# Fetching a share of the edges' source rows with indirect transfers in a four-layer graph network on one Trainium2 core

## The chip, the cores and the metric

The kernel runs on one core of one Trainium2 chip (trn2). The metric is the device time of one execution in microseconds. Three executions of the kernel before took 2534.22, 2536.92 and 2537.17 us; the median, 2536.92 us, is the time to compare with.

## The reference

A graph has 3125 nodes with 128 features and 103125 directed edges, sorted by destination node. Four graph layers follow each other, each with a residual and a layer norm. The first three (SAGE, gated, GCN) use the adjacency matrix. The fourth is a stack of three attention layers, and only these are touched by the change:

```python
h = h_in @ W
alpha = leaky_relu((h @ a_src)[src] + (h @ a_dst)[dst] + eattr @ We @ a_e, 0.2)
ea = exp(alpha - segment_max(alpha, dst)[dst])
coef = ea / segment_sum(ea, dst)[dst]
out = segment_sum(h[src] * coef[:, None], dst) + b
```

So each attention layer ends in a weighted sum: for every edge, the row `h[src]` (80 values, and a 1 for the denominator) is scaled by the edge's coefficient and added to the row of its destination.

## The kernel before, in words

The edges are padded to 816 chunks of 128 (one edge a partition); four chunks make a **quad**, and there are 204 quads. As the edges are sorted by destination, a quad's destinations lie in a window of 20 neighbouring nodes (`REG`), of which each chunk takes 8 (`WIN`). A source node has a low part (its place among 128) and a high part (one of 25 tiles, `NT`).

**Each attention layer** (the loop `for l, (din, _) in enumerate(LAYERS)`) has one block in which every engine has its own program:

- TensorE makes `h` of all nodes (L1486), ScalarE copies it to `nodes` (L1444), GpSimd scatters 25 small columns to DRAM with indirect transfers (L1234) and clears the accumulator `acc` (L1238).
- The **picks**: SyncE streams the edges' low parts (`sum_table<-e_lo`, L1210), VectorE makes one-hots of them (L1275), TensorE multiplies (L1498), and VectorE selects and reduces (L1282, L1286). That gives each edge its source's score.
- The **scores**: VectorE scans, maxima and exponentials over 128x816 arrays; the coefficients pass through DRAM and are turned by TensorE (L1529). VectorE writes them as two fp16 parts to `coef` (L1409 to L1415).
- The **attention sum**, the loop over `q in range(QUADS)` in each engine's program. Its number of passes is read from `passes_i`.

**The attention sum, by quad.** SyncE loads the quad's one-hots of the sources' low parts (`lo_hot`, two quads in a transfer, L1217). VectorE makes four one-hots of (tile, place in the window), 200 wide (`key_hot_of`, L1370), and multiplies the low one-hots with the coefficients' two parts (`coef_of`, L1361). TensorE multiplies them in 8 matmuls (L1560) to a table of coefficients: 128 low parts by 25 tiles by 20 window places. ScalarE copies the table from PSUM (L1472). After each `BATCH` of 12 quads, TensorE contracts the batch's tables with `nodes`, 25 float32 products that show as 50 matmuls (`contract`, L1542), spread over the next batch's quads. VectorE adds each quad's 20 columns to its window of `acc` (`add`, L1380), one and two batches later; each addition waits for the one before it.

VectorE runs two quads ahead of TensorE (`AHEAD_KEYS`), and the rings of one-hots and coefficients hold three quads each. Every engine executes its own program in order. GpSimd has nothing to do in the attention sum. At the end of a layer SyncE waits for all counters and clears them.

## Time and profile before

| | us |
|---|---|
| median of three executions | 2536.92 |
| profiled execution, own time | 2538.98 |
| its span, first to last instruction | 2537.3 |
| TensorE busy in the span | 1973.1 (78%) |
| VectorE busy | 1847.3 (73%) |
| ScalarE busy | 618.0 (24%) |
| GpSimd busy | 114.8 (5%) |
| mean granted TensorE clock | 0.839 of full speed |

The span stands in 40 slices of 63.4 us. In the rows of the profile PE is TensorE's matmuls, PEld its weight loads, DVE is VectorE, ACT ScalarE, POOL GpSimd and SP SyncE; a q behind a name is the engine's sequencer or queue. A row in order of time has start, duration, engine, line, operation, output<-inputs, and the number of instructions that it merges; in brackets is the idle time before it and what ended it. A row of a stretch has its ends and length, then for PE, PEld, DVE, ACT and POOL the busy time (and the number of instructions), the granted clock, the share of time in which the 16 DMA engines were busy, and GB/s. A row of a group has the count, then busy time and the mean duration of one in ns, then the idle time before them. Matmuls overlap, so the distance between two is shorter than the duration of one.

### The profile page before, as it was taken

To read this page: it belongs to the slowest core of one execution; us is meant where nothing else is said; L and a number is where in the kernel's file an instruction comes from. 1 tells how busy PE (TensorE), PEld (TensorE's weight loads), DVE (VectorE), ACT (ScalarE), POOL (GpSimd) and SP (SyncE) were. 2 spreads that over 40 slices of the span, in tenths; PEclk is the share of its full clock that TensorE was granted. 3 is DMA by queue.
4 is the path that set the end of the run, shared out by engine and by line. 5 is a ranking of instruction groups with operands and counts; after the bars stand their busy time and mean duration, and the time that the engine had idled before them with its cause. 6 is when DMAs were issued, how large, how long until landed. Compare 5 with 4: busy or idle time off the path is not lost. (4 is left out here: it accounts for less than half of the span.)

```text
span 2537.3 us, 51426 instructions
## 1 busy us (share of the span) xinstructions
PE 1973.1 (78%) x18622; PEld 1467.7 (58%) x18622; DVE 1847.3 (73%) x6156; ACT 618.0 (24%) x1088; POOL 114.8 (5%) x129
## 2 busy tenths in 40 slices
PE   3777699588758167748999976489999773899996
PEld 1333444233324066637888865368888663788885
DVE  7999601511242582989999948899999488999994
ACT  6444200111220100003333310033333100333331
POOL 1000000000100002200000031000000210000000
PEclk9999999789879655558999965589999755999997
DMA  2333300000000222842333238422232373232220
GB/s 75 113 112 111 111 1 1 0 0 1 0 0 1 85 71 83 252 143 80 84 84 84 80 103 232 139 81 86 87 84 80 102 251 126 80 87 84 84 76 26
DMA packets 110557, 214.51 MB, mean 85 GB/s; under 512 B 15743, under 2 KB 28206, under 8 KB 109486
## 3 DMA queue, kind: packets, MB, share of 16 engines
q1 hardware_dynamic: 98574, 196.71, 25.3%
q10 hardware_dynamic: 9408, 15.54, 1.8%
q8 instruction: 95, 1.56, 0.3%
q14 instruction: 80, 0.66, 0.1%
q0 software_dynamic: 2400, 0.04, 0.1%
HBM read 180.11 MB, written 32.14 MB: 84 GB/s over the span
## 5 line engine op out<-in xcount | busy, mean ns | idle before, releaser
L1542 PE MATMUL psum<-sum_table,nodes 128*81 128x240 f32 x2550 | 595.1, 366 | 0.0
L1560 PE MATMUL psum<-sum_key_hot,sum_lo_coef 128*128 128x200 bf16 x4896 | 538.3, 260 | 24.9 <-issue 14.1
L1560 PEld LDWEIGHTS psum<-sum_key_hot,sum_lo_coef 128*128 128x128 f16 x4896 | 476.5, 114 | 101.6 <-DVE sum_key_hot L1370 22.1
L1370 DVE TENSOR_SCALAR sum_key_hot<-iota_key,sum_key 128x200 bf16<-128x200 bf16 x2448 | 496.8, 267 | 35.6 <-PE psum L1560 35.1
L1472 ACT ACTIVATE sum_table<-psum 128x500 f32<-128x500 f32 x612 | 359.6, 588 | 638.3 <-PE psum L1560 628.8
L1361 DVE TENSOR_TENSOR sum_lo_coef<-sum_lo_hot,coef 128x512 f16<-128x512 f16 x1224 | 460.8, 418 | 0.1
L1542 PEld LDWEIGHTS psum<-sum_table,nodes 128*81 128x81 f32 x2550 | 354.6, 151 | 81.3
L1498 PE MATMUL psum<-as_parts,sum_table 128*128 128x25 bf16 x7344 | 231.6, 183 | 114.3 <-DVE sum_table L1275 114.3
L1498 PEld LDWEIGHTS psum<-as_parts,sum_table 128*128 128x128 bf16 x7344 | 211.8, 104 | 134.4 <-issue 134.3
L423 PE MATMUL psum<-adj,parts 128*128 128x512 bf16 (+1 forms) x1225 | 249.4, 360 | 0.0
L397 PE MATMUL psum<-adj_key_hot,adj_lo_hot 128*128 128x200 bf16 x816 | 183.5, 373 | 70.0 <-DVE adj_key_hot L306 70.0
L423 PEld LDWEIGHTS psum<-adj,parts 128*128 128x128 f16 (+1 forms) x1225 | 111.2, 100 | 153.6 <-issue 42.9
L397 PEld LDWEIGHTS psum<-adj_key_hot,adj_lo_hot 128*128 128x128 f16 x816 | 88.9, 134 | 164.3 <-DVE adj_key_hot L306 148.0
L1275 DVE TENSOR_SCALAR sum_table<-sum_table,part_id 128x1536 bf16<-128x1536 bf16 x204 | 133.7, 655 | 22.0 <-DMA sum_table<-e_lo 21.4
L371 ACT CAST adj_counts<-psum 128x500 bf16<-128x500 f32 x204 | 117.3, 575 | 130.8 <-PE psum L397 130.8
L686 DVE TENSOR_TENSOR temp<-psum,temp 128x512 f32<-128x512 f32 (+1 forms) x21 | 13.1, 625 | 164.6 <-PE psum L423 160.2
L1380 DVE TENSOR_TENSOR gat_acc<-gat_acc,psum 81x20 f32 x612 | 101.6, 166 | 42.1 <-PE psum L1542 32.3
L1234 POOL DMA_INDIRECT e_first<-asad,first_pos x75 | 82.9, 1106 | 1077.7 <-DVEq L1264 1055.8
L306 DVE TENSOR_TENSOR adj_key_hot<-iota_rep,adj_key 128x800 bf16<-128x800 bf16 x204 | 116.7, 572 | 0.0
L1286 DVE TENSOR_REDUCE as_cl<-score 128x300 f32 (+1 forms) x204 | 95.0, 466 | 27.5 <-DVE score L1282 4.2
L1282 DVE TENSOR_TENSOR score<-psum,hi_hot 128x300 f32<-128x300 f32 x204 | 95.0, 466 | 1.5 <-PE psum L1498 1.5
L354 DVE TENSOR_TENSOR adj<-adj,adj_counts 128x500 bf16 x204 | 92.8, 455 | 1.1 <-ACT adj_counts L371 1.0
(308 smaller groups left out, 1261.3 us busy)
## 6 DMA issues: line engine op xcount, KB each, us to landing
sum_table<-e_lo SPq DMA_DIRECT2D x204, 384.0 KB
sum_lo_hot<-d_lo SPq DMA_DIRECT2D x306, 256.0 KB, 2.6
d_lo<-adj_lo_hot SPq DMA_DIRECT2D x102, 256.0 KB
attr<-in_attr ACTq DMA_DIRECT2D x6, 1088.0 KB
xT<-in_xT ACTq DMA_DIRECT2D x1, 1562.5 KB, 7.1
temp<-in_x SPq DMA_DIRECT2D x6, 256.0 KB, 5.6
out<-last_z SPq DMA_DIRECT2D x6, 256.0 KB
sum_place<-d_place SPq DMA_DIRECT2D x3, 408.0 KB
```

The source lines that it names most:

```text
L306: nc.vector.tensor_tensor(key_hot[:, q % KEY_RING], iota_rep[:], key[:, None, 4 * q:4 * q + 4].to_broadcast([P, KEYS, 4]), ALU.is_equal).t ...
L371: nc.scalar.copy(counts[:, q % COUNT_RING, :], psum[:, q % COUNT_BANKS, 0:NT * REG]).then_inc(copied, 1)
L397: last = nc.tensor.matmul(to[:, :, at:at + WIN], lhsT=lo_hot[:, q % LO_RING, :, k], rhs=key_hot[:, q % KEY_RING, :, k].rearrange("p (h w) ...
L423: last = nc.tensor.matmul(psum[:, b % 2, 0:n], lhsT=table[:, s, h, :], rhs=adj[:, h, LEFT + lo:LEFT + lo + n], start=j == 0, stop=j == len ...
L1275: nc.vector.tensor_scalar(lo_T[:, k % 2, :], lo_rep[:, k % 4, :], part_id[:], None, ALU.is_equal).then_inc(lo_used, 1)
L1361: nc.vector.tensor_tensor(lo_coef[:, q % COEF_RING, part], lo_hot[:, q // 2 % LO_GROUPS, q % 2], coef[:, part, None, 4 * q:4 * q + 4].to_b ...
L1370: nc.vector.tensor_scalar(key_hot[:, q % SUM_KEY_RING, k], iota_key[:], key[:, 4 * q + k:4 * q + k + 1], None, ALU.is_equal).then_inc(key_ ...
L1380: nc.vector.tensor_tensor(window, window, psum[0:WIDE + 1, OUT_BANK + q // BATCH % 2, q % BATCH * REG:(q % BATCH + 1) * REG], ALU.add).the ...
L1472: nc.scalar.activation(table[:, b % 2, :, q % BATCH, :], psum[:, q % SUM_BANKS, 0:NT * REG].rearrange("p (h w) -> p h w", w=REG), ACT.Copy ...
L1498: last = nc.tensor.matmul(psum[:, PICK_BANK + k % 2, c * NT:(c + 1) * NT], lhsT=lo_T[:, k % 2, c * P:(c + 1) * P], rhs=as_parts[:, part, : ...
L1542: last = nc.tensor.matmul(psum[0:WIDE + 1, OUT_BANK + b % 2, 0:BATCH * REG], lhsT=nodes[:, h, 0:WIDE + 1], rhs=table[:, b % 2, h].rearrang ...
L1560: last = nc.tensor.matmul(to[:, :, at:at + WIN], lhsT=lo_coef[:, q % COEF_RING, part, :, k], rhs=key_hot[:, q % SUM_KEY_RING, k].rearrange ...
```

## The change

`QUADS` = 204 quads are cut into 6 supers of 34. A super has 6 runs of 4 quads that go through the tables as before, and between them 5 **pairs** of quads that do not pass through tables: 144 tabled quads (12 batches instead of 17) and 30 pairs, 60 quads. Counters and rings run over the tabled quads alone.

- `h` of each node is written to DRAM as a row of three bf16 parts (3 x 81 values and a zero, 488 bytes). ScalarE makes the first and second part, GpSimd the two differences (25 x 81 elements a partition each), in turns; ScalarE's queue stores the rows. GpSimd does its two differences ahead of the scatters L1234.
- GpSimd then runs a loop of its own over the passes: for each pair 8 indirect transfers, each of which fetches 128 rows by the edges' source numbers (`gather_row`, filled once in the set-up from a further load and five copies) into a ring of `SLOTS` = 6 pairs. It waits for the ring's slot to be free, and at the end resets its queue (`dma_reset`).
- VectorE makes each pair's picks, a 64-element one-hot and a 128-element product with both coefficient parts, at the second quad of a run, and adds the pair before at the same place: four chained additions and a load of two window positions.
- TensorE multiplies the pair's 24 weight tiles (8 chunks, 3 parts) with 16 columns each, after the fourth quad of a run, into two PSUM banks that held the turned coefficients. So ScalarE now copies these to SBUF (`as_cl`) first, and VectorE makes `coef` from there.
- The end of the layer waits for GpSimd too and clears eight more counters.

```diff
+RUN = 4
+RUNS_IN_SUPER = 6
+GATHERED = 2
+SUPER = RUN * RUNS_IN_SUPER + GATHERED * (RUNS_IN_SUPER - 1)
+SUPERS = QUADS // SUPER
+TABLED = SUPERS * RUN * RUNS_IN_SUPER
+PAIRS = SUPERS * (RUNS_IN_SUPER - 1)
+SLOTS = 6
+ROW = 3 * (WIDE + 1) + 1
+PAIR_BANK = 6
 BATCH = 12
-BATCHES = QUADS // BATCH
+BATCHES = TABLED // BATCH
...
+def tabled_quad(c):
+
+    run = c // RUN
+    return SUPER * (run // RUNS_IN_SUPER) + (RUN + GATHERED) * (run % RUNS_IN_SUPER) + c % RUN
+
+
+def pair_quad(p):
+
+    return SUPER * (p // (RUNS_IN_SUPER - 1)) + (RUN + GATHERED) * (p % (RUNS_IN_SUPER - 1)) + RUN
...
+    h_tab = dram("h_tab", [NP, ROW], BF16)
...
+                by_super = src_cl[:].rearrange("p (s e) -> p s e", s=SUPERS)
+                for i in range(RUNS_IN_SUPER - 1):
+                    at = 4 * ((RUN + GATHERED) * i + RUN)
+                    nc.vector.tensor_copy(gather_row[:, :, i, :], by_super[:, :, at:at + 4 * GATHERED])
...
-            valid = kb("sum_valid", [P, CH], BF16)
-            key = kb("sum_key", [P, CH])
+            valid = scan_f[:].bitcast(BF16)[:, 0:CH]
+            key = scan_b
             row_f = kb("sum_row_f", [1, QUADS])
-            row_i = kb("sum_row_i", [1, QUADS], I32)
+            row_tabled = kb("sum_row_tabled", [1, TABLED], I32)
+            row_pair = kb("sum_row_pair", [1, GATHERED * PAIRS], I32)
+            ring = kb("sum_ring", [P, SLOTS, 4 * GATHERED, ROW], BF16)
+            pick_hot = kb("sum_pick_hot", [P, 2, 4 * GATHERED, WIN], BF16)
+            pick_coef = kb("sum_pick_coef", [P, 2, 2, 4 * GATHERED, WIN], F16)
...
+                    for g in range(TABLED // 2):
                         if g >= LO_GROUPS:
                             sp.wait_ge(parts_made, 4 * (g - LO_GROUPS + 1))
-                        sp.dma_start(lo_hot[:, g % LO_GROUPS].rearrange("p a j k -> p (a j k)"), d_lo[g]
-                                     ).then_inc(lo_landed[g % LO_GROUPS], 16)
-                    sp.wait_ge(pass_done, 3)
-                    for made, most in ((key_made, CH), (parts_made, 2 * QUADS), (built, QUADS),
-                                       (copied, QUADS), (contracted, BATCHES), (added, QUADS), (prepared, 12)):
+                        sp.dma_start(lo_hot[:, g % LO_GROUPS].rearrange("p a j k -> p (a j k)"),
+                                     d_lo[tabled_quad(2 * g) // 2]).then_inc(lo_landed[g % LO_GROUPS], 16)
+                    sp.wait_ge(pass_done, 4)
...
+                nc.gpsimd.memset(row_parts[:, :, ROW - 1:ROW], 0.0)
+                pool.wait_ge(leading_made, 1)
+                nc.gpsimd.tensor_tensor(row_rest, nodes[:], part_of_row(0), ALU.subtract).then_inc(rest_made, 1)
+                pool.wait_ge(middle_made, 1)
+                nc.gpsimd.tensor_tensor(part_of_row(2), row_rest, part_of_row(1), ALU.subtract
+                                        ).then_inc(parts_split, 1)
                 pool.wait_ge(asad_made, 1)
...
+                pool.wait_ge(rows_stored, 16)
+                passes = pool.value_load(passes_i[0:1, 0:1], min_val=1, max_val=passes_most)
+                with pool.Fori(0, passes) as s:
+                    for p in range(PAIRS):
+                        if p >= SLOTS:
+                            pool.wait_ge(pair_built, p - SLOTS + 1)
+                        for k in range(4 * GATHERED):
+                            at = gather_row[:, p // (RUNS_IN_SUPER - 1), p % (RUNS_IN_SUPER - 1), k:k + 1]
+                            nc.gpsimd.indirect_dma_start(
+                                out=ring[:, p % SLOTS, k, :], out_offset=None, in_=h_tab,
+                                in_offset=bass.IndirectOffsetOnAxis(ap=at, axis=0)
+                                ).then_inc(gathered[p % SLOTS], 16)
+                    for k in range(SLOTS):
+                        pool.wait_ge(gathered[k], 16 * 4 * GATHERED * len(range(k, PAIRS, SLOTS)))
+                    nc.gpsimd.dma_reset()
+                    pool.sem_inc(pass_done, 1)
+                    pool.wait_ge(next_pass, s + 1)
...
+                def picks_of(p):
+                    first = 4 * pair_quad(p)
+                    if p >= 2:
+                        dve.wait_ge(pair_built, p - 1)
+                    nc.vector.tensor_tensor(
+                        pick_hot[:, p % 2],
+                        place[:, first:first + 4 * GATHERED, None].to_broadcast([P, 4 * GATHERED, WIN]),
+                        iota_place[:, None, :].to_broadcast([P, 4 * GATHERED, WIN]), ALU.is_equal
+                        ).then_inc(picks_made, 1)
+                    dve.wait_ge(picks_made, 2 * p + 1)
+                    nc.vector.tensor_tensor(
+                        pick_coef[:, p % 2], pick_hot[:, p % 2][:, None].to_broadcast([P, 2, 4 * GATHERED, WIN]),
+                        coef[:, :, first:first + 4 * GATHERED][:, :, :, None].to_broadcast([P, 2, 4 * GATHERED, WIN]),
+                        ALU.mult).then_inc(picks_made, 1)
...
+                def add_pair(p):
+                    dve.wait_ge(pair_built, p + 1)
+                    bases = bases_of(row_pair, GATHERED * p, GATHERED)
+                    for i in range(GATHERED):
+                        window = acc[0:WIDE + 1, 0, bass.ds(bases[i], REG)]
+                        for part in range(2):
+                            if ADDS_PAIR[p] + 2 * i + part > 0:
+                                dve.wait_ge(added, ADDS_PAIR[p] + 2 * i + part)
+                            at = (2 * i + part) * REG
+                            nc.vector.scalar_tensor_tensor(
+                                window, psum[0:WIDE + 1, PAIR_BANK + p % 2, at:at + REG], 1.0 / COEF_UNIT, window,
+                                ALU.mult, ALU.add).then_inc(added, 1)
...
+                    dve.wait_ge(coef_copied, 1)
+                    first_half, rest_half = as_cl[:, 0:4 * P], as_cl[:, 4 * P:CH]
+                    after(nc.vector.tensor_scalar(coef[:, 0, 0:4 * P], first_half, COEF_UNIT, None, ALU.mult), 8)
...
+                    for c in range(TABLED):
+                        if c % BATCH == 0 and c >= 2 * BATCH:
+                            bases = bases_of(row_tabled, c - 2 * BATCH, BATCH)
+                        if c + AHEAD_KEYS < TABLED:
+                            key_hot_of(c + AHEAD_KEYS)
+                            coef_of(c + AHEAD_KEYS)
+                        p = pair_in(c, 1)
+                        if p is not None:
+                            picks_of(p)
+                        if p:
+                            add_pair(p - 1)
+                        if c >= 2 * BATCH:
+                            add(c - 2 * BATCH, bases[c % BATCH])
+                    add_pair(PAIRS - 1)
+                    for c in range(TABLED - 2 * BATCH, TABLED):
+                        if c % BATCH == 0:
+                            bases = bases_of(row_tabled, c, BATCH)
+                        add(c, bases[c % BATCH])
...
+                act.wait_ge(nodes_made, 1)
+                nc.scalar.copy(part_of_row(0), nodes[:]).then_inc(leading_made, 1)
+                act.wait_ge(rest_made, 1)
+                nc.scalar.copy(part_of_row(1), row_rest).then_inc(middle_made, 1)
+                act.wait_ge(parts_split, 1)
+                act.dma_start(h_tab.rearrange("(t p) c -> p t c", p=P), row_parts).then_inc(rows_stored, 16)
...
+                act.wait_ge(coef_turned, 1)
+                nc.scalar.copy(as_cl[:, 0:4 * P], psum[:, COEF_BANK, 0:4 * P]).then_inc(coef_copied, 1)
+                act.wait_ge(coef_turned, 2)
+                nc.scalar.copy(as_cl[:, 4 * P:CH], psum[:, COEF_BANK + 1, 0:CH - 4 * P]).then_inc(coef_copied, 1)
+                act.wait_ge(rows_stored, 16)
...
+                def gathered_sums(p):
+                    pe.wait_ge(picks_made, 2 * p + 2)
+                    pe.wait_ge(gathered[p % SLOTS], 16 * 4 * GATHERED * (p // SLOTS + 1))
+                    if p >= 2:
+                        pe.wait_ge(added, ADDS_PAIR[p - 2] + 2 * GATHERED)
+                    for i in range(GATHERED):
+                        for k in range(4):
+                            at = STARTS[k] - STARTS[0]
+                            for part in range(3):
+                                wide = P if part < 2 else WIDE + 1
+                                to = psum[0:wide, PAIR_BANK + p % 2, 2 * i * REG:2 * (i + 1) * REG].rearrange(
+                                    "m (a w) -> m a w", a=2)
+                                last = nc.tensor.matmul(
+                                    to[:, :, at:at + WIN],
+                                    lhsT=ring[:, p % SLOTS, 4 * i + k, part * (WIDE + 1):part * (WIDE + 1) + wide],
+                                    rhs=pick_coef[:, p % 2, :, 4 * i + k, :],
+                                    start=k == 0 and part == 0, stop=k == 3 and part == 2, skip_group_check=True)
+                    last.then_inc(pair_built, 1)
...
+                        p = pair_in(c, RUN - 1)
+                        if p is not None:
+                            gathered_sums(p)
```

## Rows read from the trace of the kernel before

**Rows 1.** The page's 40 slices: VectorE, GpSimd, TensorE's granted clock (tenths).

```profile
DVE  7999601511242582989999948899999488999994
...
POOL 1000000000100002200000031000000210000000
...
PEclk9999999789879655558999965589999755999997
```

**Rows 2.** Busy time by stretch: first sum, next layer's preparation, steady part of the sum.

```profile
1147.00:1482.00 335.00, 326.09 (x2482) 273.15 (x2482) 309.15 (x1422) 119.89 (x204) 0.00 (x0) 0.99 0.28 78
...
1484.00:1647.00 163.00, 93.05 (x2517) 84.44 (x2517) 125.50 (x246) 7.32 (x27) 29.08 (x26) 0.50 0.61 184
...
1184.00:1460.00 276.00, 276.00 (x2140) 233.15 (x2139) 265.02 (x1231) 103.43 (x176) 0.00 (x0) 1.00 0.30 83
```

**Rows 3.** Groups of instructions, 240 us of the first sum.

```profile
L1542 PE MATMUL psum<-sum_table,nodes 128*81 128x240 f32 x637 | 150.0, 366 | 0.0
...
L1560 PE MATMUL psum<-sum_key_hot,sum_lo_coef 128*128 128x200 bf16 x1224 | 132.2, 257 | 0.0
...
L1370 DVE TENSOR_SCALAR sum_key_hot<-iota_key,sum_key 128x200 bf16<-128x200 bf16 x610 | 123.7, 265 | 9.8 <-PE psum L1560 9.8
...
L1361 DVE TENSOR_TENSOR sum_lo_coef<-sum_lo_hot,coef 128x512 f16<-128x512 f16 x306 | 115.0, 416 | 0.0
...
L1472 ACT ACTIVATE sum_table<-psum 128x500 f32<-128x500 f32 x154 | 90.5, 588 | 151.3 <-PE psum L1560 148.4
```

**Rows 4.** Order of time: VectorE's cycle without additions, then with them.

```profile
1159.15 0.82 DVE L1370 TENSOR_SCALAR sum_key_hot<-iota_key,sum_key 128x200 bf16<-128x200 bf16 x4
...
1160.54 0.82 DVE L1370 TENSOR_SCALAR sum_key_hot<-iota_key,sum_key 128x200 bf16<-128x200 bf16 x4
...
1303.71 0.80 DVE L1370 TENSOR_SCALAR sum_key_hot<-iota_key,sum_key 128x200 bf16<-128x200 bf16 x4
...
1305.19 0.80 DVE L1370 TENSOR_SCALAR sum_key_hot<-iota_key,sum_key 128x200 bf16<-128x200 bf16 x4
```

**Rows 5.** Order of time: the end of the first sum.

```profile
1466.89 11.50 PE L1542 MATMUL psum<-sum_table,nodes 128*81 128x240 f32 x56
...
1478.53 3.51 DVE L1380 TENSOR_TENSOR gat_acc<-gat_acc,psum 81x20 f32 x12 [6.62 <-PE psum L1542]
```

**Rows 6.** Order of time: scatters alone and beside VectorE's one-hots.

```profile
1498.18 0.96 POOL L1234 DMA_INDIRECT e_first<-asad,first_pos  x1 [0.30 <-issue]
...
1512.50 0.95 POOL L1234 DMA_INDIRECT e_first<-asad,first_pos  x1 [0.30 <-issue]
...
1512.97 0.84 DVE L1275 TENSOR_SCALAR sum_table<-sum_table,part_id 128x1536 bf16<-128x1536 bf16 x1
...
2037.99 0.61 DVE L1275 TENSOR_SCALAR sum_table<-sum_table,part_id 128x1536 bf16<-128x1536 bf16 x1
...
2038.23 1.20 POOL L1234 DMA_INDIRECT e_first<-asad,first_pos  x1 [0.30 <-issue]
```

**Rows 7.** Order of time: GpSimd clears the accumulator beside VectorE.

```profile
1032.20 2.89 POOL L1238 MEMSET gat_acc<- 81x3328 f32 x1
...
1032.29 3.23 DVE L1275 TENSOR_SCALAR sum_table<-sum_table,part_id 128x1536 bf16<-128x1536 bf16 x1
```

**Rows 8.** One line: GpSimd's element-wise sum, min/median/max ns, by shapes.

```profile
L486 POOL TENSOR_TENSOR adj<-adj,ident_bf x25: 268/400/407, 679.1 to 687.8; 128x128 bf16<-128x128 bf16 x24, 128x53 bf16<-128x53 bf16 x1
```

**Rows 9.** Order of time: 36 short matmuls of the picks, weight loads.

```profile
1502.50 1.04 PEld L1498 LDWEIGHTS psum<-as_parts,sum_table 128*128 128x128 bf16 x36 [7.08 <-issue]
```

**Rows 10.** Busy time and DMA share within the picks.

```profile
1050.00:1100.00 50.00, 37.41 (x1188) 34.22 (x1188) 45.71 (x101) 0.00 (x0) 0.00 (x0) 0.50 0.79 261
```

**Rows 11.** The page's DMA queues and issues (landing time last).

```profile
q1 hardware_dynamic: 98574, 196.71, 25.3%
...
sum_lo_hot<-d_lo SPq DMA_DIRECT2D x306, 256.0 KB, 2.6
```

**Rows 12.** Busy time and granted clock in the adjacency's stage.

```profile
100.00:125.00 25.00, 19.13 (x86) 9.33 (x87) 24.87 (x65) 12.36 (x22) 0.00 (x0) 1.00 0.31 116
```

More of the change, by code:

```diff
@@ L59 @@
 assert CH == ITERS * BODY
-assert QUADS % BATCH == 0 and BATCH * REG <= 512
+assert TABLED % BATCH == 0 and BATCH * REG <= 512 and QUADS == SUPERS * SUPER and 2 * BATCH > RUN
 F32 = mybir.dt.float32
@@ L74, in ev, with pair_in, adds_before @@
     return NB * step + block + 1
+def tabled_quad(c):
[3 more added lines that the diff above has]
+    return SUPER * (p // (RUNS_IN_SUPER - 1)) + (RUN + GATHERED) * (p % (RUNS_IN_SUPER - 1)) + RUN
+def pair_in(c, place):
+    run = c // RUN
+    if c % RUN != place or run % RUNS_IN_SUPER == RUNS_IN_SUPER - 1:
+        return None
+    return run // RUNS_IN_SUPER * (RUNS_IN_SUPER - 1) + run % RUNS_IN_SUPER
+def adds_before():
+    tabled, pairs, n = [], [], 0
+    for c in range(TABLED):
+        p = pair_in(c, 1)
+        if p:
+            pairs.append(n)
+            n += 2 * GATHERED
+        if c >= 2 * BATCH:
+            tabled.append(n)
+            n += 1
+    pairs.append(n)
+    n += 2 * GATHERED
+    for c in range(2 * BATCH):
+        tabled.append(n)
+        n += 1
+    return tabled, pairs, n
+ADDS_TABLED, ADDS_PAIR, ADDS = adds_before()
 class Chain:
```

145 lines of the change are left out of this document (83 added, 62 removed).

## The prediction, made before the changed kernel ran

> **What bounds the kernel now.** I read the slices first [rows 1]: VectorE is at 8 or 9 tenths in the three attention sums, TensorE's clock is at 9 or more there and at 5 between them, and GpSimd is idle in the sums. The windows [rows 2] give a sum as 335.0 us (1147 to 1482) and the next layer's preparation as 163 us. In the steady part TensorE is never idle and VectorE is busy for 265 of 276 us. The groups [rows 3] hold 154 quads in 240 us, **1.56 us a quad**. VectorE alone would need 1.39 us without additions and 1.48 us with them [rows 4], so TensorE sets the pace with VectorE 5% behind. The sum ends with TensorE's last batch and twelve chained additions of VectorE, 3.51 us, 0.29 us each [rows 5].
>
> So the change takes work from both engines that limit the sum and gives part of it to GpSimd. It pays if GpSimd keeps up.
>
> **TensorE.** 60 quads leave, 144 x 1.56 = 224 us stay. A pair adds 24 matmuls with 16 columns. Lower bound: 36 short matmuls in 1.04 us, 0.029 us each [rows 9], so 0.7 us. Upper bound: L1560, 132.2 us for 1224, 0.108 us each [rows 3], so 2.6 us. I take 1.0 us, as 16 columns are nearest to the picks' 25. TensorE: 254 us and the end, no longer the bound.
>
> **VectorE.** 144 x 1.39 = 200 us, and 120 additions within the loop at 0.09 us, 11 us. A pair adds two small products (64 and 128 elements; between nothing and L1361's 0.416 us each, I take 0.25 us) with a wait between them (0.1 us), four chained additions at 0.29 us = 1.17 us, and two window positions (0.15 us): 1.9 us, 57 us for 30. With 2.4 us at the start and 14.8 us after its last one-hot (0.9 us for the last quad's matmuls, 10.3 us for 50 of the 56 matmuls of 11.50 us, 3.6 us of additions) that makes 285 us before contention.
>
> **GpSimd's issue.** A scatter alone takes 0.96 us and 0.30 us until the next, a pitch of 1.26 us [rows 6]. A gather has 128 descriptors too but 488 bytes for each. Beside VectorE's one-hots a scatter takes 1.20 us, a pitch of 1.50, when it begins 0.24 us after one; and a one-hot that begins 0.47 us into a scatter takes 0.84 instead of 0.61 us [rows 6]. So the two engines hold each other up, by about 0.25 us at most. In the picks the disputed instruction fills 0.6 of 1.5 us. In the sum VectorE has one at nearly all times, but a shorter one, 0.27 or 0.42 us, so that each wait is shorter. Bounds: 1.26 us, and 1.9 us (two waits, each for a whole multiply of VectorE and some of the next). **I take 1.45 us**, nearest to the scatters beside one-hots. For VectorE I take 0.10 us a gather (between 0 and 0.22), 192 x 0.10 = 19 us: 304 us.
>
> The row shows the exclusive side of it: while GpSimd clears the accumulator for 2.89 us, a one-hot of VectorE lasts 3.23 us [rows 7]. The Trainium skill, SBUF — State Buffer, in its part on the ports, says that the shared pair is a lock held for the whole instruction, and that a transfer issued by GpSimd can't write its descriptors meanwhile. By that rule the gathers would slow, and so the change would gain less than the idle GpSimd promises; how much is left to the rows.
>
> **The sum by GpSimd.** The six slots are filled before it: 48 x 1.45 = 70 us, after the scatters, within the 163 us. The other 24 pairs are issued as slots come free: 6.6 us until the first is free (four quads at 1.40, its matmuls 1.0), 192 x 1.45 = 278.4 us, landing 2.6 us (as the one-hots' load [rows 11]; short packets from scattered rows may take twice that), then the last pair's matmuls 1.0, four quads 6.2, the last batch and additions 13.9 us. Sum: **308.7 us**. It and VectorE's 304 us are so near that they delay each other where two runs stand without a pair between them; 4 us for that. **313 us against 335: 22 us less a layer.**
>
> **The preparation gets longer.** (a) GpSimd's two differences of 2025 elements. L486 has 400 ns for 128 elements and 268 for 53 [rows 8], 1.76 ns an element and 0.17 us: 3.7 us each. They fall in the picks and stop a one-hot there as the clearing does [rows 7]. Less VectorE's free 0.5 us, 2 x 3.2 = 6.4 us. Bounds: 2 and 12 us. The scatters behind them start some 18 us later (ScalarE's `nodes`, within its 7.3 us of the stretch [rows 2], two copies of 2025 elements, 2.4 us each by L1472's 588 ns for 500 [rows 3], and the differences). That is hidden: the scores want them after the picks, which at 1188 matmuls in 50 us [rows 10], 68 times 36 a layer, last 103 us. (b) 48 gathers beside picks and scores delay VectorE: 2.5 us, between 0 and 10. (c) Transfers: 3200 packets of rows and 6144 of gathers. A packet of the hardware queue takes 0.253 x 16 x 2537 / 98574 = 104 ns [rows 11], at most 61 us of all 16 engines, half of it within the picks, where the DMA engines are 0.79 busy [rows 10]. 103 us of picks leave 22 us: 2.5 us, between 0 and 10. (d) The coefficients' copy by ScalarE, on the path: L1472 has 588 ns [rows 3], with its handover 1.0 us. (e) Eight counters more to clear: 2 us pass now between the sum and the next layer for twelve, so 0.8 us. Together **13.2 us a layer**. Once, in the set-up: a load and five copies, 2 us (0 to 5).
>
> SyncE loads 72 instead of 102 pairs of one-hots; they are never waited for, so nothing. ScalarE copies 60 tables fewer; it idles 151 us of 240 [rows 3], nothing. `dma_reset` comes 20 us before VectorE's end: nothing, unless it takes longer than that.
>
> **Sum.** 3 x (-22 + 13.2) + 2 = -24.4 us. The profiled execution took 2538.98 us (span 2537.3), 2.1 us above the median. So 2514.6 us for it, **2513 us** for the median.
>
> **Rivals.**
> - **Lighter contention** (15%): pitch 1.30 us, VectorE loses 0.05 us. VectorE then bounds at 295 us, 297 with the rest; preparation 11 us: 3 x (-38 + 11) + 2 = -79, 2458 us. For it: the pitch of 1.26 us alone [rows 6]. Against: VectorE's duty of 0.96 [rows 2].
> - **GpSimd becomes the bound and the kernel slower** (30%). Its place is the wait for `gathered` in front of the pair's matmuls; behind it stand all tabled quads of TensorE, and VectorE, which is three quads ahead at most. Each 0.1 us of pitch costs 19.2 us a layer. The change is worth nothing from (335 - 13.9 - 4 - 30.3) / 192 = **1.49 us** on, and the pitch in the picks is 1.50. At 1.7 us a sum takes 357 us: 3 x (22 + 13.2) + 2 = +108 us, 2645 us.
> - **Starved gathers** (4%): each of two waits of a gather ends only at an addition, whose input from PSUM leaves the port free. One addition comes in a quad of 1.56 us, so the pitch is 3.1 us, a sum 626 us: 3448 us. The Trainium skill, SBUF — State Buffer, names both a tensor_scalar in its fast modes and two inputs in SBUF as holders; all but the additions are such.
> - **The clock falls** (2%) while TensorE waits for gathers: at 1.2 instead of 2.4 GHz a quad takes 3.1 us, the sum 480 us, 2970 us. Against: it stays at 1.00 with TensorE busy for 19 of 25 us [rows 12]; here 254 of 313.
> - **The change doesn't do what it says** (1%): more than one pass. The 610 one-hots for 154 quads fit one.
>
> **How the numbers follow.** A measurement tells about 0.2% (5 us) from no change. My case (48%) has its own range, 2470 to 2560: faster 36, the same 6, slower 6. With the rivals: faster 0.51, the same 0.07, slower 0.42. The range 2440 to 2665 leaves out a third of the light case, pitches above 1.75 us, and the last three rivals, about 20%.
>
> **What would show it.** GpSimd at 9 in the slices of the sums; the gathers' pitch there, 1.45 us; a wait of TensorE's pair matmuls for the ring's transfers, from the seventh pair on; the tabled cycle unchanged at 1.4 to 1.6 us; pair matmuls near 1 us; four additions in 1.2 us; two one-hots of 3 to 4 us in each layer's picks. I am wrong if the pitch is below 1.35 or above 1.5 us, if VectorE's own work for a pair is far from 1.9 us, or if the preparation grows by over 20 us.

## The result, and the profile after

The changed kernel took **2468.09 us** (median of four runs, 2456.72 to 2470.59) against 2537.05 us in the same series: 0.9722 of it, 95% interval 0.9691 to 0.9753. It is faster by 69 us, where 24 us were forecast. The profiled execution took 2470.59 us (span 2468.9), 68.4 us less than the one of before.

The slices of VectorE, of GpSimd and of TensorE's clock answer to [rows 1]:

```profile
DVE  7999711511251564688999848889998478899874
...
POOL 2000000000010000571877727727777276477760
PEclk9999999798869855555999975569999755699987
```

VectorE is at 8 or 9 tenths in the sums as before, and the clock stays at 9 or more there; late in the third sum they fall to 7 and to 8. GpSimd stands mostly at 7. The windows (first sum; next preparation), against the first two of [rows 2]:

```profile
1164.00:1460.00 296.00, 261.26 (x2472) 216.31 (x2472) 253.98 (x1182) 84.58 (x144) 206.92 (x192) 0.98 0.38 102
1460.00:1642.00 182.00, 94.88 (x2524) 85.82 (x2524) 138.98 (x264) 12.11 (x31) 92.83 (x77) 0.50 0.65 192
```

GpSimd (192 instructions) is busy for 206.92 of the 296 us, 7 tenths where 9 were forecast: the 0.30 us between two gathers count as idle.

From the first matmul of a sum to its last addition the three sums lasted 335.0, 335.4 and 335.0 us before, and last **295.6, 296.8 and 303.6** now: 109.4 us less. Their starts come 17.0, 9.0 and 14.1 us later behind the end of the stage ahead, 40.1 us more, and the part after the last sum is 1.0 us longer. 109.4 - 41.1 = 68.3 us. So the preparation is as forecast, and the sums gave 43 us more than forecast.

The groups of 200 us of the first sum (1200 to 1400), against [rows 3]:

```profile
L1335 POOL DMA_INDIRECT sum_ring<-h_tab,gather_row x149 | 155.9, 1046 | 45.4 <-issue 45.4
L1703 PE MATMUL psum<-sum_table,nodes 128*81 128x240 f32 x440 | 103.5, 366 | 0.0
L1740 PE MATMUL psum<-sum_key_hot,sum_lo_coef 128*128 128x200 bf16 x842 | 92.8, 257 | 12.5 <-issue 11.7
L1476 DVE TENSOR_SCALAR sum_key_hot<-iota_key,scan_b 128x200 bf16<-128x200 bf16 x422 | 89.1, 282 | 0.4 <-PE psum L1740 0.4
L1466 DVE TENSOR_TENSOR sum_lo_coef<-sum_lo_hot,coef 128x512 f16<-128x512 f16 x212 | 79.1, 411 | 0.0
```

149 gathers in 200 us are **1.34 us each**. VectorE waits 0.4 us in front of its one-hots, so here it sets the pace. 106 tabled quads and 22 pairs in 200 us, with 1.96 us a pair (below), leave (200 - 43) / 106 = 1.48 us a quad, the cycle of before with additions [rows 4]. A gather that is held stretches the quad around it, 1.57 us from 1301.60 to the next pick below, but over 88 quads of the sum, those with an addition, no pair and no long wait of VectorE, the mean is 1.50 us: VectorE loses some 0.02 us to a gather.

The gathers follow VectorE's cycle: 80 of these 88 quads hold the start of one gather, and of 24 quads with a pair, most of them 3.5 us long, 15 hold three and 8 two. Six gathers in three quads of 1.50 us and one of 3.5 us make 1.33 us each.

One pair's cycle in order of time:

```profile
1301.23 1.26 POOL L1335 DMA_INDIRECT sum_ring<-h_tab,gather_row  x1 [0.30 <-issue]
1301.60 0.16 DVE L1501 TENSOR_TENSOR gat_acc<-gat_acc,psum 81x20 f32 x1
...
1302.80 1.40 POOL L1335 DMA_INDIRECT sum_ring<-h_tab,gather_row  x1 [0.30 <-issue]
1303.17 0.21 DVE L1484 TENSOR_TENSOR sum_pick_hot<-sum_place,iota_place 128x64 bf16<-128x64 f32 x1
...
1304.09 0.90 DVE L1515 SCALAR_TENSOR_TENSOR gat_acc<-psum,gat_acc 81x20 f32 x4 [0.39 <-issue]
1304.50 0.95 POOL L1335 DMA_INDIRECT sum_ring<-h_tab,gather_row  x1 [0.30 <-issue]
1305.13 0.17 DVE L1501 TENSOR_TENSOR gat_acc<-gat_acc,psum 81x20 f32 x1
...
1305.76 0.94 POOL L1335 DMA_INDIRECT sum_ring<-h_tab,gather_row  x1 [0.30 <-issue]
...
1307.00 1.05 POOL L1335 DMA_INDIRECT sum_ring<-h_tab,gather_row  x1 [0.30 <-issue]
```

From the first pick at 1303.17 to the next quad's addition at 1305.13 a pair costs VectorE 1.96 us (forecast 1.9). A gather that meets nothing lasts 0.94 us, as a scatter does [rows 6]. One that is held up ends about 0.9 to 1.0 us after a *short* instruction of VectorE begins: 1301.60 + 0.89, 1303.17 + 1.03.

The end of that sum:

```profile
1427.84 1.16 PE L1722 MATMUL psum<-sum_pick_coef,sum_ring 128*128 128x16 f16 x24 [5.01 <-issue]
...
1430.47 0.82 DVE L1476 TENSOR_SCALAR sum_key_hot<-iota_key,scan_b 128x200 bf16<-128x200 bf16 x4 [3.81 <-PE psum L1740]
...
1435.33 0.94 POOL L1335 DMA_INDIRECT sum_ring<-h_tab,gather_row  x1 [0.30 <-issue]
...
1456.16 3.51 DVE L1501 TENSOR_TENSOR gat_acc<-gat_acc,psum 81x20 f32 x12 [6.61 <-PE psum L1703]
```

TensorE's pair matmuls wait 5.01 us and VectorE behind them 3.81 us. TensorE's waits of over 1 us stand at 1384, 1407, 1417 and 1428 and nowhere earlier: the ring's head start carries the sum for 220 us, and only then does GpSimd's issue decide. The last gather starts 24.3 us before the end.

### The profile page after: what moved, and what is told of

Same layout as the page of the kernel before. It is cut to its first block and busy times, and to the rows that moved or that the text cites. A ratio compares the mean times of both kernels' runs of the same rounds, so it can differ in the third digit from the quotient of the medians.

```text
span 2468.9 us, 50956 instructions
## 1 busy us (share of the span) xinstructions
PE 1790.2 (73%) x18592; PEld 1305.5 (53%) x18592; DVE 1705.2 (69%) x5447; ACT 526.4 (21%) x920; POOL 925.6 (37%) x859
## 5 line engine op out<-in xcount | busy, mean ns | idle before, releaser
L1335 POOL DMA_INDIRECT sum_ring<-h_tab,gather_row x720 | 783.5, 1088 | 373.8 <-issue 237.0
L1740 PE MATMUL psum<-sum_key_hot,sum_lo_coef 128*128 128x200 bf16 x3456 | 398.0, 265 | 63.2 <-issue 40.2
L1703 PE MATMUL psum<-sum_table,nodes 128*81 128x240 f32 x1800 | 424.3, 370 | 0.0
L1740 PEld LDWEIGHTS psum<-sum_key_hot,sum_lo_coef 128*128 128x128 f16 x3456 | 333.1, 116 | 123.0 <-DVE sum_key_hot L1476 55.7
L1633 ACT ACTIVATE sum_table<-psum 128x500 f32<-128x500 f32 x432 | 253.6, 587 | 604.1 <-PE psum L1740 598.4
L1476 DVE TENSOR_SCALAR sum_key_hot<-iota_key,scan_b 128x200 bf16<-128x200 bf16 x1728 | 362.9, 279 | 27.5 <-PE psum L1740 26.1
L1466 DVE TENSOR_TENSOR sum_lo_coef<-sum_lo_hot,coef 128x512 f16<-128x512 f16 x864 | 322.3, 412 | 0.1
L1703 PEld LDWEIGHTS psum<-sum_table,nodes 128*81 128x81 f32 x1800 | 253.9, 153 | 60.4
L1379 DVE TENSOR_SCALAR sum_table<-sum_table,part_id 128x1536 bf16<-128x1536 bf16 x204 | 155.0, 760 | 36.2 <-DMA sum_table<-e_lo 35.3
L1722 PEld LDWEIGHTS psum<-sum_pick_coef,sum_ring 128*128 128x128 bf16 (+1 forms) x2160 | 79.5, 109 | 51.9 <-issue 41.9
L1722 PE MATMUL psum<-sum_pick_coef,sum_ring 128*128 128x16 f16 (+1 forms) x2160 | 80.3, 176 | 35.5 <-issue 35.5
```

The costliest lines, as they stand in the source:

```text
L1335: nc.gpsimd.indirect_dma_start(out=ring[:, p % SLOTS, k, :], out_offset=None, in_=h_tab, in_offset=bass.IndirectOffsetOnAxis(ap=at, axis=0 ...
L1379: nc.vector.tensor_scalar(lo_T[:, k % 2, :], lo_rep[:, k % 4, :], part_id[:], None, ALU.is_equal).then_inc(lo_used, 1)
L1466: nc.vector.tensor_tensor(lo_coef[:, c % COEF_RING, part], lo_hot[:, c // 2 % LO_GROUPS, c % 2], coef[:, part, None, 4 * q:4 * q + 4].to_b ...
L1476: nc.vector.tensor_scalar(key_hot[:, c % SUM_KEY_RING, k], iota_key[:], key[:, 4 * q + k:4 * q + k + 1], None, ALU.is_equal).then_inc(key_ ...
L1633: nc.scalar.activation(table[:, b % 2, :, c % BATCH, :], psum[:, c % SUM_BANKS, 0:NT * REG].rearrange("p (h w) -> p h w", w=REG), ACT.Copy ...
L1703: last = nc.tensor.matmul(psum[0:WIDE + 1, OUT_BANK + b % 2, 0:BATCH * REG], lhsT=nodes[:, h, 0:WIDE + 1], rhs=table[:, b % 2, h].rearrang ...
```

## Experiments

Unless said, a time is that of one profiled run; the sums of the changed kernel, 295.6, 296.8 and 303.6 us (mean 298.7), are what they are held against. The preparations vary more than the sums from one profile to the next. The one kernel that was profiled twice (`seven_split`, experiment 10) took 2.8, 4.0 and 4.0 us longer for them in its second profile, and in `gap` (experiment 7), whose edit leaves them alone, they are 3.4, 1.0 and 3.1 us longer than in the changed kernel. So a single run settles no difference of less than some 4 us a layer there.

**1. Four slots.** `SLOTS = 6` becomes `4`.

> The ring of gathered rows holds 4 pairs instead of 6, so GpSimd enters a sum with 32 of its 192 gathers done ahead of it instead of 48. Theory 1, GpSimd's issue sets the end of a sum once the head start is used up (in the changed kernel 192 gathers at a mean pitch of 1.383 us plus 30.3 us around them give 295.8 against 295.6 us measured): 16 more gathers lie inside each sum, 16 x 1.38 = 22 us per sum, about +66 us in all, some 2535 us. Theory 2, VectorE or TensorE set the pace and the waits of 10 us per layer for gathered rows are incidental: less than 5 us in all. Under theory 1 TensorE's first long wait for gathered rows comes earlier than 220 us into the sum.

2540.5 us, 72 us more; sums of 325.9, 318.6 and 321.7 us, 23.4 more in the mean, against 22 by theory 1. TensorE's waits for rows begin 75 us into the sum (1.93 us at 1239, 3.73 at 1251). This shows that GpSimd's issue sets the end once the head start is gone.

**2. Seven slots.**

```
-SLOTS = 6
+SLOTS = 7
-LO_GROUPS = 4
+LO_GROUPS = 3
```

> The ring holds 7 pairs instead of 6 (the space comes from one group less of the low one-hots' buffer). Theory 1, GpSimd's issue sets the end: 8 gathers fewer inside each sum, 8 x 1.38 = 11 us per sum, cut short where VectorE's own work becomes the limit (about 285 to 288 us), so -8 to -11 us per sum, -24 to -33 in all, 2436 to 2445 us. Theory 2, VectorE or TensorE set it: within 5 us of the changed kernel's 2468. If the smaller buffer costs something it shows at the start of a sum as waits of TensorE for low one-hots.

2442.29 us (2441.62 to 2444.08), 0.9620 of before (0.9604 to 0.9636). Sums 285.8, 290.9 and 290.4. In the first, TensorE never waits for rows, and VectorE is never idle before a one-hot; the group of 1165 to 1485:

```profile
L1476 DVE TENSOR_SCALAR sum_key_hot<-iota_key,scan_b 128x200 bf16<-128x200 bf16 x568 | 119.4, 278 | 0.0
```

So 285.8 us is VectorE's own limit, for which the forecast had 285 before contention. The other two still have one or two waits of 1.0 to 2.8 us for rows.

**3. The smaller buffer alone.** `LO_GROUPS = 3`, six slots.

> Only the low one-hots' buffer is smaller, 3 groups instead of 4, as in slots7, with 6 slots in the ring. If the 26 us that slots7 gained are the slot's, this is the changed kernel's time, 2468 +- 6 us, sums of 296 to 304 us. If the smaller buffer had a share in it, it shows here: the sums are shorter than 294 us, or longer than 306 us where it costs.

2472.2 us, sums 296.4, 296.9 and 304.9: the gain of experiment 2 is the slot's.

**4. Half of the gathers.**

```
-for k in range(4 * GATHERED):
+for k in range(0, 4 * GATHERED, 2):
...
-lhsT=ring[:, p % SLOTS, 4 * i + k, part * (WIDE + 1):part * (WIDE + 1) + wide],
+lhsT=ring[:, p % SLOTS, 4 * i + k // 2 * 2, part * (WIDE + 1):part * (WIDE + 1) + wide],
```

> GpSimd issues 4 of each pair's 8 gathers and the short matmuls read each gathered block twice; this leaves out half of the gathered rows (their places in the sum get other rows). VectorE's and TensorE's instructions stay as they are. Theory 1, GpSimd sets the end of a sum: its queue is now half as long and no longer the last, and a sum takes what VectorE takes, 280 to 288 us against 296 to 304, so -8 to -20 us per sum and -30 to -50 in all. Theory 2, VectorE or TensorE set it already: -3 us per sum or less.

2435.93 us, sums 287.2, 287.7 and 287.6. GpSimd now waits for free slots, 151.6 us in one sum:

```profile
L1335 POOL DMA_INDIRECT sum_ring<-h_tab,gather_row x96 | 116.9, 1218 | 174.2 <-PE psum L1722 151.6 <-issue 22.7
...
L1476 DVE TENSOR_SCALAR sum_key_hot<-iota_key,scan_b 128x200 bf16<-128x200 bf16 x568 | 120.2, 287 | 0.0
```

With GpSimd out of the way the sum takes VectorE's 287 us. In the changed kernel the two limits are only 10 us apart.

**5. No pair work.**

```
-nc.vector.tensor_tensor(
-    pick_hot[:, p % 2],
...
+dve.sem_inc(picks_made, 2)
...
-for i in range(GATHERED):
-    for k in range(4):
...
-last.then_inc(pair_built, 1)
+pe.sem_inc(pair_built, 1)
...
-nc.vector.scalar_tensor_tensor(
...
+dve.sem_inc(added, 2 * GATHERED)
```

> Leaves out the picks, the short matmuls and the additions of all 24 pairs of a sum (60 gathered quads' part of each attention sum, 48 with pairs' padding as the case may be, is missing); the gathers are issued as before and a semaphore count stands in for each step left out, so that they still run in the ring's order. If VectorE's pair work of 1.9 us x 24 = 46 us per sum is what holds GpSimd's pitch at 1.32 us (six gathers to one 7.91 us cycle of VectorE), the gathers now run at their own length of about 1.05 us a piece or less and a sum ends with TensorE's tabled quads: 144 x 1.558 + 18 = 242 us, -55 us per sum, -160 in all, about 2310 us. If GpSimd's pitch is its own and nothing of VectorE's, it stays 1.32 to 1.38 and a sum takes 280 to 295 us, -3 to -15 per sum.

2476.69 us; sums 301.9, 299.6 and 296.4. (A sum has 30 pairs, not the 24 named there: six are gathered ahead of it, 24 within.) My own expectation of 242 us fell: relieved of 59 us of pair work, VectorE idles 62.5 us for TensorE, TensorE for rows, and the gathers are no faster, 1.43, 1.41 and 1.40 us. The order of time shows why:

```profile
1403.15 1.27 POOL L1335 DMA_INDIRECT sum_ring<-h_tab,gather_row  x1 [0.30 <-issue]
1403.52 0.16 DVE L1492 TENSOR_TENSOR gat_acc<-gat_acc,psum 81x20 f32 x1
...
1404.72 1.26 POOL L1335 DMA_INDIRECT sum_ring<-h_tab,gather_row  x1 [0.30 <-issue]
1405.09 0.16 DVE L1492 TENSOR_TENSOR gat_acc<-gat_acc,psum 81x20 f32 x1
...
1412.24 0.94 POOL L1335 DMA_INDIRECT sum_ring<-h_tab,gather_row  x1 [0.30 <-issue]
```

While VectorE runs, one gather passes per quad, 1.57 us, each ending 0.9 us behind an addition. While VectorE waits, they come every 1.25 us. That is the fastest any run showed, so GpSimd has a floor of 1.25 x 192 = 240 us and, with 30 around it, 270 us a sum. A pair's pick and additions, far from hindering GpSimd, come with two or three gathers in the changed kernel.

**6. No head start.** GpSimd's loop waits for the third quad's one-hots.

```
+pool.wait_ge(key_made, 4 * AHEAD_KEYS + 4)
```

> GpSimd starts its gathers only with a sum's third quad of one-hots, so that none of the 240 lies in the preparation. Theory 1, GpSimd's issue sets the end: 48 more gathers lie inside a sum, 48 x 1.36 = 65 us, less 7 us that GpSimd waited in the sum before: +58 to +66 per sum. For the preparation: if the 48 gathers cost it what the forecast took (2.5 us beside the picks and most of 2.5 us in the transfers), it shortens by 3 to 5 us per layer; if its longer waits for table rows come from the store of the node rows and not from the gathers, by less than 1 us. Sum and preparation together: +55 to +62 per layer, 2635 to 2655 us in all.

2617.1 us, below the expected 2635: the sums grew by 53 us in the mean (348.8, 353.5 and 352.4), since VectorE now waits more and the pitch falls to 1.345 in the first. The preparations are 6.5, 3.7 and 2.6 us shorter, **4.2 us a layer**, as expected, though that is no more than two profiles of one kernel can differ by.

**7. Starved gathers.** The first 24 quads of a sum have no additions of tabled quads. There the changed kernel has gathers of 4.0 us (two, three and three in the three sums, one of them of 3.07):

```profile
1186.92 4.00 POOL L1335 DMA_INDIRECT sum_ring<-h_tab,gather_row  x1 [0.30 <-issue]
...
1189.88 0.22 DVE L1484 TENSOR_TENSOR sum_pick_hot<-sum_place,iota_place 128x64 bf16<-128x64 f32 x1
...
1190.83 0.90 DVE L1515 SCALAR_TENSOR_TENSOR gat_acc<-psum,gat_acc 81x20 f32 x4 [0.40 <-issue]
1191.22 1.35 POOL L1335 DMA_INDIRECT sum_ring<-h_tab,gather_row  x1 [0.30 <-issue]
```

The gather sees two runs of one-hots and two of products pass, from 1187.09 to 1189.88, and ends 1.04 us behind the start of the pair's first pick. Three kernels ask what an opening is. First a copy from PSUM in each of the first 22 quads:

```
+if c < 2 * BATCH - AHEAD_KEYS:
+    nc.vector.tensor_copy(idle_out[:, c, :], psum[0:WIDE + 1, OUT_BANK + 1, 0:REG])
```

> Adds one copy from PSUM of 81 partitions x 20 elements on VectorE to each of a sum's first 22 quads, where no tabled addition is made yet (22 x about 0.17 us, output unused). Theory A, a gather's waits on GpSimd end only where VectorE reads PSUM or waits (in the changed kernel the 4.0 us gathers of the first 24 quads end where VectorE waits, and later there are six gathers to a cycle with four tabled and four pair additions): the gathers of 4 us vanish, the pitch over the first 24 quads falls from 1.79 us to 1.3 to 1.4 us, the ring drains later, TensorE's waits for rows at a sum's end shrink, and a sum takes 5 to 8 us less (about 289 us; -15 to -24 in all). Theory B, the long gathers come from the transfers or the queue at a sum's start: they stay at 4 us in the same places, and a sum takes 0 to 4 us more.

No gather over 1.7 us is left where the copies are made. One of 3.85 us stands in the second sum at 1691.78, behind the last copy and ahead of the first addition. But the sums are 296.0, 301.1 and 297.3 us, 0.5 less in the mean, and the whole 2476.16 us. The place was right and the worth was not: three more gathers get through between 1180 and 1200 (13 for 10), worth 4 us, and 22 x 0.16 = 3.5 us are paid for them. That balance is an estimate; over whole sums the mean pitch fell from 1.393 to 1.385 us only.

Then the tabled additions' second input from SBUF:

```
-psum[0:WIDE + 1, OUT_BANK + c // BATCH % 2, c % BATCH * REG:(c % BATCH + 1) * REG],
+addend[:],
...
+nc.vector.memset(addend[:], 1.0).then_inc(prepared, 1)
```

> The tabled additions take their second input from a constant tile in SBUF instead of from PSUM, so the tabled quads' part of the sum is replaced by constants; VectorE's instructions are as many and as long to within some hundredths of a us. Theory A, a gather gets on only where VectorE reads PSUM or waits: with the additions no longer an opening the gathers stretch through the whole sum as they did in its first 24 quads (pitch at least 1.79 us), TensorE waits for rows from early on, and a sum takes 340 to 440 us (+45 to +140 per sum, 2600 to 2900 us in all). Theory B, it is VectorE's busy time as such that slows a gather, whatever it reads: the sum stays at 296 +- 3 us, 2468 +- 8 us in all.

2488.49 us, sums 305.5, 300.7 and 299.7: nothing like 340 us. Gathers pass beside these additions as before:

```profile
1302.32 1.29 POOL L1336 DMA_INDIRECT sum_ring<-h_tab,gather_row  x1 [0.30 <-issue]
...
1302.69 0.18 DVE L1502 TENSOR_TENSOR gat_acc<-gat_acc,sum_addend 81x20 f32 x1
```

Last the copy of the first kernel, but 16-bit and within SBUF:

```
+nc.vector.tensor_copy(idle_out[:, c, :], iota_key[0:WIDE + 1, 0:REG])
```

> As the kernel gap, but the added instruction of the first 22 quads copies 81 x 20 elements from SBUF to SBUF in 16 bits. Theory A2, what lets a gather through is a VectorE instruction of a certain kind (a read from PSUM, or 32-bit operands, as the tabled additions had in gap and sbufadd) and not the boundary between two instructions: the 4.0 us gathers of the first 24 quads stay, in the places where the changed kernel has them. Theory B2, any short instruction, or the boundary it brings, lets one through: no gather over 1.8 us in the first 24 quads, 13 gathers in the 20 us behind 1180 as in gap, against 10 in the changed kernel. A sum takes 294 to 304 us either way.

2459.98 us, sums 296.3, 294.2 and 297.0, no gather over 1.7 us in the first 24 quads:

```profile
1186.67 1.28 POOL L1336 DMA_INDIRECT sum_ring<-h_tab,gather_row  x1 [0.30 <-issue]
1187.04 0.16 DVE L1568 COPY sum_idle_out<-iota_key 81x20 bf16<-81x20 bf16 x1
```

So theory A and A2 are out: the kind of the short instruction does not matter (20 elements from PSUM or SBUF, 32 or 16 bits; the pick's 64). Where each quad has one, no gather took over 1.7 us ahead of the first addition. The reverse does not hold. Of the gathers ahead of the first addition, 37 in the changed kernel's three sums have no short instruction beside them, and 36 of them take 0.94 to 1.13 us, the other 1.96. In the kernel of experiment 5 there is no short instruction at all up to the first addition, and its 72 gathers without one beside them take 1.70 us at most. For most of that stretch they pass once a quad, every 1.40 us:

```profile
1178.26 1.09 POOL L1335 DMA_INDIRECT sum_ring<-h_tab,gather_row  x1 [0.31 <-issue]
1178.44 0.94 DVE L1476 TENSOR_SCALAR sum_key_hot<-iota_key,scan_b 128x200 bf16<-128x200 bf16 x4
1179.16 0.76 DVE L1466 TENSOR_TENSOR sum_lo_coef<-sum_lo_hot,coef 128x512 f16<-128x512 f16 x2
1179.65 1.09 POOL L1335 DMA_INDIRECT sum_ring<-h_tab,gather_row  x1 [0.30 <-issue]
```

The Trainium skill, SBUF — State Buffer, section "Who interferes with whom", has the shared pair held for one whole instruction. By that rule the 4.0 us gather should have got its turn at one of the boundaries that passed it, and here the measurement decides. Why some gathers in a stretch without short instructions pass in 1.1 us and others are held for 4.0 stays open (those at 1192.88 and 1194.27 begin at the same place of VectorE's cycle, 0.16 and 0.17 us ahead of the one-hots), and so does what in a short instruction makes the opening, its length or the pause around it.

**8. GpSimd's differences.** In the changed kernel, first layer:

```profile
1003.14 3.90 POOL L1315 TENSOR_TENSOR sum_table<-nodes,sum_table 128x2025 f32<-128x2025 f32 x1 [37.98 <-ACT sum_table L1597]
...
1003.94 3.51 DVE L1379 TENSOR_SCALAR sum_table<-sum_table,part_id 128x1536 bf16<-128x1536 bf16 x1 [0.94 <-DMA sum_table<-e_lo]
...
1009.04 3.89 POOL L1317 TENSOR_TENSOR sum_table<-sum_table 128x2025 bf16<-128x2025 f32 x1 [2.00 <-ACT sum_table L1599]
...
1009.85 3.48 DVE L1379 TENSOR_SCALAR sum_table<-sum_table,part_id 128x1536 bf16<-128x1536 bf16 x1
```

As at the clearing [rows 7], a one-hot stands until the difference is over. One kernel makes each in five pieces, one leaves them out.

```
-nc.gpsimd.tensor_tensor(row_rest, nodes[:], part_of_row(0), ALU.subtract)
+for h in range(0, NT, 5):
+    nc.gpsimd.tensor_tensor(row_rest[:, h:h + 5], nodes[:, h:h + 5], part_of_row(0)[:, h:h + 5], ALU.subtract)
...
```

> Each of GpSimd's two differences of 2025 elements (3.9 us) is made in five pieces of 405 elements, some 0.8 to 0.9 us each, so GpSimd spends a little more in total. Theory A, VectorE stands still during a difference (its one-hots there took 3.5 us against 0.76 us), and it is the length of one instruction that costs, since VectorE gets a turn between pieces: no one-hot of over 1.5 us is left and the preparation shortens by 1 to 2 us per stalled piece, -3 to -5 us per layer, -9 to -15 in all. Theory B, the total of GpSimd's work is what VectorE pays: no one-hot is over 1.5 us, but as much is lost in small pieces, and the time changes by less than 3 us.

2469.42 us. The one-hots beside the pieces last 1.20 to 1.35 us, and the preparations are 1.4, 1.8 and 1.3 us shorter, 4.5 in all: less than theory A's 9 to 15 and more than theory B's 3. The sums are 3.4 us longer in all. But against `gap`, which ran beside it on the same chip and has the undivided differences, the preparations are 12.0 us shorter in all. So this run does not decide between the two.

```
-nc.gpsimd.tensor_tensor(row_rest, nodes[:], part_of_row(0), ALU.subtract)
-nc.gpsimd.tensor_tensor(part_of_row(2), row_rest, part_of_row(1), ALU.subtract
...
+nc.scalar.copy(part_of_row(1), nodes[:])
+nc.scalar.copy(part_of_row(2), nodes[:])
```

> Leaves out GpSimd's two differences; ScalarE writes all three parts from the whole rows, so the middle and last parts have other values. If the two differences cost the preparation what the forecast took (6.4 us per layer), it shortens by 5 to 8 us per layer, 15 to 24 in all, 2444 to 2453 us. If VectorE's other waits there (for the table rows, 4.6 us per layer more than before) hide it, by less than 3 us per layer.

2457.25 us; preparations 4.4, 2.6 and 3.4 us shorter, **3.5 us a layer**, between the two expectations; against `gap`, of the same chip, they are 6.0 us a layer shorter. The one-hots of the picks take 138.7 us in the whole kernel against

```profile
L1379 DVE TENSOR_SCALAR sum_table<-sum_table,part_id 128x1536 bf16<-128x1536 bf16 x204 | 155.0, 760 | 36.2 <-DMA sum_table<-e_lo 35.3
```

16.3 us less, 5.4 us a layer. Their waits for the table rows are 45.1 us for 35.3, but `gap` and `sbufadd`, of the same chip and with the differences in place, have 42.8 and 45.9 us: the longer waits are not shown to come from the edit. The store also starts earlier without the differences, at 1003.0 us for 1013.0. So the differences are worth between 3.5 and 6.0 us a layer.

**9. The store of the node rows**, left out in layers 2 and 3.

```
-act.dma_start(h_tab.rearrange("(t p) c -> p t c", p=P), row_parts).then_inc(rows_stored, 16)
+act.sem_inc(rows_stored, 16)
```

> In layers 2 and 3 the store of the node rows (1525 KB) is left out, so that the gathered quads read layer 1's rows. If the store has a share in the preparation's loss beside the differences (3.5 us per layer) and the gathers (4.2 us), the preparations of layers 2 and 3 shorten by 3 to 5.5 us each, 6 to 11 in all, 2457 to 2462 us, and VectorE waits less for table rows there. If the transfer lies in a time when the queues have room, they shorten by less than 1 us each.

2451.35 us; both preparations are shorter, by 6.1 and 6.2 us, more than expected, and VectorE waits 15.8 instead of 22.8 us for table rows in them. Against `lo3` (experiment 3), of the same chip, they are 5.8 and 6.5 us shorter, so **the store is a part of the preparation's loss that is clear of the spread.** Layers 2 and 3 lost 9.0 and 14.1 us to the change, 11.6 in the mean; store 6.1, differences 3.0 and gathers 3.2 (their means in these two layers) make 12.3. With the spread named above, and 5.0 us for the differences if they are held against `gap`, that fit is no proof, and whether the store or the differences cost more stays open.

**10. Together.** Seven slots and the pieces; then the same with gap16's copies, beside the first once more on one chip.

> 7 slots (3 groups of low one-hots) and the differences in five pieces each. If the two gains lie in different places, as the traces of slots7 (sums 286 to 291 us against 296 to 304) and split (preparation shorter by 1.3 to 1.8 us per layer) have it, they add: 2442 - 4.5 = 2438 us, 2434 to 2442. If the preparation's gain is taken back by its transfers, it stays at 2442 +- 2 us.

2428.76 us, but from 2424.28 to 2442.12; 0.9564 of before (0.9544 to 0.9585). The profiled run was the slowest, with sums of 292.2, 290.4 and 292.4 us and gathers of up to 8.05 us at their starts.

> seven_split once more beside seven_split16, so that their difference is of one chip: 2424 to 2442 us, as before. If the spread comes from where the first gathers fall between VectorE's instructions, its profile again has gathers of 4 or 8 us in the first 24 quads, in other places than before.

2442.99 us (2440.52 to 2454.85), 0.9622 (0.9606 to 0.9638). The two series of one kernel differ by 14 us, so that the pieces give nothing over seven slots alone (2442.29) that these runs can establish.

> seven_split with gap16's short 16-bit copies in the first 22 quads of each sum (22 x 0.16 = 3.5 us more of VectorE's time per sum). If starved gathers at a sum's start delay its end, the gathers over 3 us vanish, TensorE's waits for rows at the end of a sum (1.6 to 5.3 us in seven_split's profile) vanish, and a sum takes 286 to 290 us against 290 to 292; the time is 2 to 10 us below seven_split's on the same chip, with a smaller spread. If VectorE's queue is the limit with seven slots, the copies cost their 3.5 us per sum and it is 5 to 11 us slower.

2445.76 us (2439.76 to 2446.37), 0.9625 (0.9609 to 0.9641): 2.8 us above its partner. The starved gathers and TensorE's waits for rows vanish, and all three sums become equal, 289.8, 289.8 and 289.7 us, against 292.7, 291.4 and 292.7. That is seven slots' 285.8 us and the copies' 3.5: VectorE is the limit. A sum is 2.5 us shorter than its partner's all the same, and in gap16 2.8 us; between the two series' medians nothing of it shows.

The two profiled runs of seven_split, 2442.12 and 2454.85 us, tell where the 12.7 us between them lie: 10.8 us in the preparations and 1.8 us in the sums, and VectorE's waits for table rows are 49.4 us for 42.1. Starved gathers in the sums do not part these two. Why the runs at 2424 us are faster stays open, as they have no profile. As one kernel gave 0.9564 and 0.9622 in two series, a difference of 0.006 between two kernels of different series proves nothing.

## Why the prediction was right in sign and wrong in size

- **Which engine ends the sum: right.** The form of the sum held: 30.3 + 192 x 1.383 = 295.8 us against 295.6 measured, and experiments 1, 2 and 4 moved it as it says.
- **The pitch: the step that failed.** Forecast 1.45 us, taken as nearest to the scatters beside one-hots [rows 6]; measured 1.383, 1.389 and 1.407 us, and 1.34 in the steady part. 192 x 0.067 = 13 us of the 17 us that the first sum was too long. The picks' row was the wrong neighbour: its one-hots last 0.61 us, while in the sum a quad without a pair passes a gather in 1.50 us and a quad with one passes two or three in 3.5. That is a description of the traces; what decides at which instruction a gather gets through stays open (experiment 7).
- **The 4 us for the two limits' mutual delay: nothing of it showed.** They are the rest of the 17.
- **VectorE's 0.10 us a gather: some 0.02.** Its quad is 1.48 to 1.50 us for 1.48, and its own limit is 286 to 288 us (experiments 2 and 4), not 304. The 285 before contention were right, with a pair at 1.96 us for 1.9.
- **TensorE: right in its cost, wrong in where it waits.** A pair's 24 matmuls took 0.87 to 1.16 us for 1.0. The first waits for the ring were named for the seventh pair; they came after 220 us, as VectorE sets the pace while the head start lasts.
- **The rivals.** Lighter contention came nearest, with 1.30 us and -79 us, but in part by luck: it had VectorE end the sum at 297 us, where GpSimd's issue ended it and VectorE's own limit is 286. GpSimd did become the bound of a sum, yet at a pitch below the break-even. Starved gathers exist, only in stretches without a short instruction, and cost 3 to 4 us a sum by the estimate of experiment 7, not 290. The reason given for the opening, an input in PSUM, is refuted. The clock fell only to 0.89 or 0.90 over a sum where TensorE waited most (experiment 6). The 2970 us given for that rival leave out the 39.6 us of the preparations, and the 3448 us for starved gathers are 3 us short of their own terms.
- **The preparation: the total right, the parts partly by luck.** 40.1 us with the set-up, for 41.6. The differences lasted 3.9 us for 3.7, and are worth 3.5 to 6.0 us, where 6.4 was forecast. Gathers: 4.2 us, within the 2.5 beside the picks and a share of the 2.5 in the transfers. The store: 6.1 us, where (c) had 2.5 for all transfers. That term was too small. As the total came out right, other terms were too large, or the spread of up to 4 us a layer hides the rest; the runs do not tell which. Step (c) counted on 22 us that the DMA engines have left in the picks; yet VectorE already waited 21.4 us for table rows in the kernel before, all three layers together, so that a transfer ahead of them is not absorbed.

## What to carry to other kernels

Where an idle engine is given work and a ring lets it run ahead, a stage lasts the longer of two sums: the pace of the engines that consume, and (issues within the stage) x pitch; measure both apart (halve the issues, change the slots) before tuning either, since here one slot was worth 26 us and an eased VectorE nothing. When break-even lies close to the assumed price (1.49 against 1.45 us), the price is the forecast: take it from the row whose neighbours on the other engine look most like the new place's, not from the row with the same opcode. Before a saving is read from one stage of one run, look how far that stage differs in runs whose edit leaves it alone. A store that follows an idle stretch is not free if a later transfer in the same stage is already waited for.

## What the hardware showed that was not expected

- Gathers of 128 rows of 488 bytes are issued as fast as scatters of single words: 0.94 us and 0.30 between two.
- Beside a busy VectorE one gather passes in a quad, every 1.40 us where the quad has no short instruction (0.94 to 1.13 us long as a rule) and every 1.48 to 1.61 us with an addition in it (0.94 to 1.30 us). But in a stretch without short instructions some gathers are held for 4 us, and up to 8; a short instruction in each quad prevents that, whether it reads PSUM or SBUF, in 16 or 32 bits.
- GpSimd's difference in five pieces takes 5.11 us in place of 3.90, and the one-hots beside it 1.20 to 1.35 us in place of 3.5.
